# Routed expert tiles of 128 rows in split fp32r, or of 32 rows, four to a quad, in fp32

## What was changed

Tiles have 32 rows; at most 44 are needed, which are 11 quads. The four tiles of a quad (lanes) can belong to four experts. Each lane is a matmul with 32 stationary columns that writes its own 32 partitions of the bank, in plain fp32 without a split. Lane 0 reads its weights from `w_all`; those of lanes 1 and 2 are loaded again from DRAM by DMA, gate and up into two buffers in turn and down into one; those of lane 3 are copied out of `w_all`, gate and down by ScalarE and up by VectorE. The buffers `lane_gu[1]` lie where the shared expert's weights lay. The plan is computed on all 128 partitions, and a row's coefficient is picked with a compare and a sum.

```diff
+SLOTS = 32
+LANES = P // SLOTS
 TILES = (TOKENS * TOP + EXPERTS * (SLOTS - 1)) // SLOTS
+QUADS = -(-TILES // LANES)
 CAP = -(-TOKENS // SLOTS) * SLOTS
...
+        at_gu = [room(3 * 4 * GATE_UP) for _ in range(2)]
+        lane_gu = [stack(at_gu[b], *[(f"gate_up{b}_{j}", [P, GATE_UP], F32) for j in range(1, LANES)]) for b in range(2)]
+        sh_hi, sh_lo = stack(at_gu[1], ("sh_hi", [P, EXPERT_COLS], F32R), ("sh_lo", [P, EXPERT_COLS], F32R))
...
+        lane_down = stack(at_k, *[(f"down_{j}", [P, MT * HID], F32) for j in range(1, LANES)])
...
+            def load_rows(i):
                 if i >= XS:
                     sp.wait_ge(select_ready, i - XS + 1)
                     sp.wait_ge(coef_t_ready, i - XS + 1)
-                row = sp.value_load(tile_row[0:1, i:i + 1], min_val=0, max_val=ROWS - SLOTS)
-                sp.dma_start(xs[i % XS][:], x_rows[bass.ds(row, SLOTS)]).then_inc(d_xs[i % XS], 16)
+                for j in range(LANES):
+                    lane = slice(SLOTS * j, SLOTS * (j + 1))
+                    row = sp.value_load(tile_row[SLOTS * j:SLOTS * j + 1, i:i + 1], min_val=0, max_val=EXPERTS * CAP)
+                    sp.dma_start(xs[i % XS][lane], x_rows[bass.ds(row, SLOTS)]).then_inc(d_xs[i % XS], 16)
+
+            def lane_weights(i):
+
+                made = []
+                for j in (1, 2):
+                    e = sp.value_load(tile_expert[SLOTS * j:SLOTS * j + 1, i:i + 1], min_val=0, max_val=EXPERTS - 1)
+                    made.append(w_exp[bass.ds(e, 1)].rearrange("one p c -> p (one c)"))
+                return made
+
+            def load_gate_up(i, weights):
+                if i >= 2:
+                    sp.wait_ge(up_ps, i - 1)
+                for j in range(2):
+                    sp.dma_start(lane_gu[i % 2][j][:], weights[j][:, 0:GATE_UP]).then_inc(d_lane_gu[i % 2], 16)
+
+            def load_down(i, weights):
+                if i >= 1:
+                    sp.wait_ge(rows_ps, i)
+                for j in range(2):
+                    sp.dma_start(lane_down[j][:], weights[j][:, GATE_UP:]).then_inc(d_lane_down, 16)
+
+            load_rows(0)
+            lanes = [lane_weights(0)]
+            load_gate_up(0, lanes[0])
+            for i in range(1, XS):
+                load_rows(i)
+            lanes.append(lane_weights(1))
+
+            sp.wait_ge(downed, UNITS)
+            load_gate_up(1, lanes[1])
+            for i in range(QUADS):
+                if i + 2 < QUADS:
+                    lanes.append(lane_weights(i + 2))
+                    load_gate_up(i + 2, lanes[i + 2])
+                load_down(i, lanes[i])
+                if i + XS < QUADS:
+                    load_rows(i + XS)
...
+            def lane_gate(i, at):
+                n = KH * MID
                 if i >= 2:
                     act.wait_ge(up_ps, i - 1)
-                copy(t_hi[b][:, matrix * n:(matrix + 1) * n],
-                     w_all[:, bass.ds(at + matrix * n, n)]).then_inc(tw_hi, 1)
-
-            def expert_of(i):
-                return act.value_load(tile_expert[0:1, i:i + 1], min_val=0, max_val=EXPERTS - 1) * EXPERT_COLS
-
-            def slots_high(i):
+                copy(lane_gu[i % 2][2][:, 0:n], w_all[:, bass.ds(at, n)]).then_inc(lane_gate_act, 1)
+
+            def lane_down_copy(i, at):
+                if i >= 1:
+                    act.wait_ge(rows_ps, i)
+                copy(lane_down[2][:], w_all[:, bass.ds(at + GATE_UP, MT * HID)]).then_inc(lane_down_act, 1)
...
-            def tile_low(i, matrix, e):
-                b, n = i % 2, KH * MID
-                dve.wait_ge(tw_hi, 2 * i + matrix + 1)
-                at = slice(matrix * n, (matrix + 1) * n)
-                nc.vector.tensor_tensor(t_lo[b][:, at], w_all[:, bass.ds(e * EXPERT_COLS + matrix * n, n)],
-                                        t_hi[b][:, at].bitcast(F32), ALU.subtract).then_inc(tw_lo, 1)
-
-            def coefficient(i, e):
-
-                dve.wait_ge(d_xs[i % XS], 16 * (i // XS + 1))
-                nc.vector.tensor_copy(coef_t[i % 2][:], xs[i % XS][:, bass.ds(e + AT_COEF, 1)]).then_inc(coef_t_ready, 1)
-
-            def slots_low(i):
-                dve.wait_ge(xe_h, i + 1)
-                nc.vector.tensor_tensor(xe_lo[i % 2][:].rearrange("p k t -> p (k t)"), bank_of_x(i),
-                                        xe_hi[i % 2][:].rearrange("p k t -> p (k t)").bitcast(F32),
-                                        ALU.subtract).then_inc(xe_l, 1)
+            def weights_of(i):
+
+                return dve.value_load(tile_at[3 * SLOTS:3 * SLOTS + 1, i:i + 1], min_val=0,
+                                      max_val=(EXPERTS - 1) * EXPERT_COLS)
+
+            def lane_up(i, at):
+                n = KH * MID
+                if i >= 2:
+                    dve.wait_ge(up_ps, i - 1)
+                nc.vector.tensor_copy(lane_gu[i % 2][2][:, n:2 * n], w_all[:, bass.ds(at + n, n)]).then_inc(lane_up_dve, 1)
...
+            def coefficient(i):
+
+                dve.wait_ge(d_xs[i % XS], 16 * LANES * (i // XS + 1))
+                if i >= 2:
+                    dve.wait_ge(h_mid_ready, i - 1)
+                nc.vector.scalar_tensor_tensor(own_coef[:], expert_ids[:], plan_e[:, i:i + 1],
+                                               xs[i % XS][:, AT_COEF:AT_TOK], ALU.is_equal, ALU.mult,
+                                               accum_out=coef_t[i % 2][:]).then_inc(coef_t_ready, 1)
...
-            def tile_product(i, matrix, dst):
+            def place_of(i):
+
+                return pe.value_load(tile_at[0:1, i:i + 1], min_val=0, max_val=(EXPERTS - 1) * EXPERT_COLS)
+
+            def lanes_product(dst, left, chunks, first, others):
+
+                for k in range(chunks):
+                    for j in range(LANES):
+                        lane = slice(SLOTS * j, SLOTS * (j + 1))
+                        last = nc.tensor.matmul(dst[lane], left(k)[:, lane], first(k) if j == 0 else others[j - 1](k),
+                                                start=(k == 0), stop=(k == chunks - 1), skip_group_check=True)
+                return last
+
+            def gate_or_up(i, matrix, dst, at):
                 b = i % 2
-                return product(dst, split(KH, (lambda k: xe_hi[b][:, k], lambda k: xe_lo[b][:, k]),
-                                          (lambda k: tile_weight(t_hi[b], matrix, k),
-                                           lambda k: tile_weight(t_lo[b], matrix, k))))
+
+                def piece(t):
+                    return lambda k: t[:, (matrix * KH + k) * MID:(matrix * KH + k + 1) * MID]
+
+                pe.wait_ge(lane_up_dve if matrix else lane_gate_act, i + 1)
+                return lanes_product(dst, lambda k: xe[b][:, k], KH,
+                                     lambda k: w_all[:, bass.ds(at + (matrix * KH + k) * MID, MID)],
+                                     [piece(t) for t in lane_gu[b]])
+
+            def down_rows(i, at):
+                b = i % 2
+
+                def piece(t):
+                    return lambda m: t[:, m * HID:(m + 1) * HID]
+
+                pe.wait_ge(lane_down_act, i + 1)
+                pe.wait_ge(d_lane_down, 32 * (i + 1))
+                return lanes_product(ps_rows, lambda m: hT[b][:, m * P:(m + 1) * P], MT,
+                                     lambda m: w_all[:, bass.ds(at + (GATE_UP + m * HID), HID)],
+                                     [piece(t) for t in lane_down])
...
+            pe.wait_ge(d_experts, 16 * EXPERTS)
+            places = [None] * QUADS
+            for i in range(QUADS + 2):
                 b = i % 2
-                if i < TILES:
-                    pe.wait_ge(xe_l, i + 1)
-                    pe.wait_ge(tw_lo, 2 * i + 1)
+                if i < QUADS:
+                    places[i] = place_of(i)
+                    pe.wait_ge(d_lane_gu[b], 32 * (i // 2 + 1))
+                    pe.wait_ge(xe_ready, i + 1)
                     if i >= 1:
                         pe.wait_ge(silu_t_ready, i)
                         pe.wait_ge(h_mid_ready, i)
                     else:
                         pe.wait_ge(silu_ready, UNITS)
                         pe.wait_ge(mid_ready, UNITS)
-                    tile_product(i, 0, ps_tgate).then_inc(gate_ps, 1)
-                    pe.wait_ge(tw_lo, 2 * i + 2)
-                    tile_product(i, 1, ps_tup).then_inc(up_ps, 1)
-                if 1 <= i <= TILES:
+                    gate_or_up(i, 0, ps_tgate, places[i]).then_inc(gate_ps, 1)
+                    gate_or_up(i, 1, ps_tup, places[i]).then_inc(up_ps, 1)
+                if 1 <= i <= QUADS:
                     pe.wait_ge(h_mid_ready, i)
-                    pe.wait_ge(xe_l, min(i + 2, TILES))
+                    pe.wait_ge(xe_ready, min(i + 2, QUADS))
                     for m in range(MT):
-                        last = nc.tensor.transpose(ps_hT[:, m * SLOTS:(m + 1) * SLOTS],
```

(150 more changed lines are left out.)

60 lines of the change are left out of this document (28 added, 32 removed).

## The computation

```python
logits = xt @ gate_w.T                                   # xt: 592 x 256
_, idx = jax.lax.top_k(logits + beta, K)                 # K = 2 of 8 experts
probs = jax.nn.sigmoid(jnp.take_along_axis(logits, idx, axis=-1))
c = jnp.zeros((B, E), xt.dtype).at[jnp.arange(B)[:, None], idx].add(probs)
g = jnp.einsum('bh,ehm->bem', xt, gate_proj_w)           # 256 -> 512
u = jnp.einsum('bh,ehm->bem', xt, up_proj_w)
h = jax.nn.silu(g) * u
eo = jnp.einsum('bem,emh->beh', h, down_proj_w)          # 512 -> 256
combined = jnp.einsum('beh,be->bh', eo, c)
...
return (combined + shared_out).reshape(B0, S0, H0)
```

## Baseline

| what | value |
|---|---|
| median of 3 runs | 252.19 us |
| the profiled execution's own time / its span | 253.0 us / 251.2 us |
| TensorE matmuls busy | 221.4 us (88%) |
| VectorE / ScalarE busy | 153.3 us (61%) / 123.2 us (49%) |
| DMA mean over the span | 112 GB/s |
| first and last matmul of `t_lo` with the rows | at 137.1 and 237.0 us |
| chain of waits, 137.04 to 140.03 us | the split copies `t_hi`, `t_lo` and their issue, no matmul |
| last down product | 243.05 to 244.94 us |
| granted TensorE clock from 137.6 us to the end | 0.99 |
| 34 `t_hi` copies on ScalarE / 34 `t_lo` subtractions on VectorE | 1.055 us / 1.221 us each |

### One profiled run, no edit

The page is one execution under the profiler, slowest core; times in us unless marked ns, Lnnn a source line. Parts: engine busy times, 40 slices in busy tenths (PEclk is TensorE's granted clock), DMA queues, the critical chain, the costliest instruction groups (busy, mean ns, idle before and its releaser), DMA issues.

```text
span 251.2 us, 3926 instructions
## 1 busy us (share of the span) xinstructions
PE 221.4 (88%) x1196; PEld 177.7 (71%) x1196; DVE 153.3 (61%) x383; ACT 123.2 (49%) x243; POOL 49.0 (19%) x68
## 2 busy tenths in 40 slices
PE   0679866899999997879899889999999999999992
PEld 0669844644544546879799678888888888888871
DVE  1487999642444478554745866666666666666412
ACT  5255555645443342413253766565566556655211
POOL 8376363300011138464400000000000000000000
PEclk9999999599999998668999999999999999999997
DMA  7999999997000017122012010000001000000002
GB/s 238 283 365 357 349 399 426 429 402 270 0 0 3 0 28 273 33 47 63 9 37 69 10 37 22 23 22 25 23 22 26 22 22 22 25 0 0 3 1 97
DMA packets 13786, 28.14 MB, mean 112 GB/s; under 512 B 2839, under 2 KB 11046, under 8 KB 12614
## 3 DMA queue, kind: packets, MB, share of 16 engines
q1 hardware_dynamic: 11622, 26.58, 30.0%
q0 software_dynamic: 2144, 1.32, 2.4%
HBM read 20.27 MB, written 7.60 MB: 111 GB/s over the span
## 4 chain that ended last, share of the span: by engine, by line
PE 76%; DVE 15%; issue 2%; DMA 2%; ACT 2%; SPq 1%; ACTq 0%; DVEq 0%
PE bank L1026 47%; PE bank L1166 8%; PE bank L1089 8%; PE bank L1266 3%; PE bank L1043 2%; DMA id_sb<-ident_in 2%; PE bank L1103 2%; PE bank L1110 2%; DVE heads L863 1%; PE bank L1074 1%; DVE k_own L879 1%; PE bank L1206 1%; PE bank L1139 1%; DVE heads L867 1%; DVE xn L766 1%
## 5 line engine op out<-in xcount | busy, mean ns | idle before, releaser
L788 DVE TENSOR_TENSOR t_lo<-w_all,t_hi 128x1024 fp32r<-128x1024 f32 x34 | 41.5, 1221 | 16.1 <-ACT t_hi L576 16.1
L576 ACT ACTIVATE t_hi<-w_all 128x1024 fp32r x34 | 35.9, 1055 | 5.5 <-issue 4.2
L1026 PE MATMUL bank<-w_all,hT 128*128 x136 | 32.2, 379 | 0.8 <-ACT hT L576 0.8
L1026 PE MATMUL bank<-t_hi,xe_hi 128*128 128x512 f32 x68 | 28.3, 416 | 0.9 <-DVE h L998 0.9
L1026 PEld LDWEIGHTS bank<-w_all,hT 128*128 128x128 f32 x136 | 24.8, 189 | 3.7 <-issue 1.0
L1026 PE MATMUL bank<-t_hi,xe_lo 128*128 128x512 f32 x68 | 26.9, 395 | 0.0
L1026 PE MATMUL bank<-t_lo,xe_hi 128*128 128x512 f32 x68 | 26.8, 395 | 0.0
L576 ACT ACTIVATE y_hi<-bank 128x256 fp32r<-128x256 f32 x17 | 6.5, 385 | 38.4 <-PE bank L1026 38.4
L1089 PE MATMUL bank<-select,y_hi 128*128 128x296 f32 x68 | 20.4, 320 | 1.4 <-DVE y_lo L1010 1.4
L1166 PE MATMUL bank<-probs,v_one 111*32 111x444 f32 x48 | 21.5, 549 | 0.0
L1010 DVE TENSOR_TENSOR y_lo<-bank,y_hi 128x256 fp32r<-128x256 f32 x17 | 7.2, 425 | 22.7 <-ACT y_hi L576 22.7
(11 more groups left out here) (172 smaller groups left out, 488.1 us busy)
## 6 DMA issues: line engine op xcount, KB each, us to landing
w_all<-w_exp_in SPq DMA_DIRECT2D x8, 1536.0 KB, 16.5
routed_rows<-zeros SPq DMA_DIRECT2D x1, 5576.0 KB, 25.9
xs<-routed_rows SPq DMA_DIRECT2D x17, 136.0 KB, 2.1
xraw<-x_in SPq DMA_DIRECT2D x6, 333.0 KB, 6.2
sh_raw<-w_sh_in SPq DMA_DIRECT2D x1, 1536.0 KB, 10.2
tok_raw<-w_tok_in SPq DMA_DIRECT2D x2, 384.0 KB, 3.9
out_dram<-result SPq DMA_DIRECT2D x2, 296.0 KB, 2.8
rest_raw<-w_qkv_in SPq DMA_DIRECT2D x1, 384.0 KB, 6.0
```

Source lines behind the costliest of these rows:

```text
L576: return nc.scalar.activation(dst, src, ACT.Copy)
L788: nc.vector.tensor_tensor(t_lo[b][:, at], w_all[:, bass.ds(e * EXPERT_COLS + matrix * n, n)], t_hi[b][:, at].bitcast(F32), ALU.subtract).t ...
L1026: last = nc.tensor.matmul(dst, left, right, start=(i == 0), stop=(i == len(pairs) - 1))
```

## Timing with the edit

Run time went up by 12.2%.

The kernel after takes 282.19 us (median of 4 runs, 281.74 to 285.47) beside 252.23 us before on the same chip: 1.122 times the time before, 95% interval 1.111 to 1.132. The profiled execution has a span of 280.2 us.

What follows compares the result with a forecast made beforehand. TensorE was taken to set the pace: eleven quads of 8.7 us are 96 us, plus 4, against 106, and the 2 to 3 us split-copy wait goes. Stated saving about 10 to 13 us; forecast 240 us, range 229 to 258.

Steps and rivals of the forecast that it cites:

- eleven quads of 8.7 us: Routed part after the change: about 8 us of TensorE plus 0.5 to 1 us of weight loading per quad, 96 us.
- 4 us at the start: Start of the routed part: 4 us added because the second quad's weights may load only when the shared expert is done.
- 106 us: Routed part before the change: seventeen tiles of 128 rows at 6.26 us each on TensorE.
- 2 to 3 us for the first split copies: Before the change: a wait for the first split copies, 2 to 3 us, which was to go.
- TensorE's part: Routed quads: four 32-column fp32 matmuls run at once; gate and up 3.6 us, down near 1.9, quad about 8.
- what was put on top for twice as many weight loads of the array: TensorE in a quad: an unsized allowance for twice as many weight loads, within the about 8 us.
- 17 tiles of 6.26 us: Routed part before: each 128-row tile takes TensorE 6.26 us with no gap between its pieces.
- The rival that was named: Routed quads: four lanes run only two at a time, quad 12.7 us, kernel about 285 us; slower given 0.20.
- the overlap of the weight loads: DMA in each quad: 3.3 MB in 8 us at 399 to 429 GB/s, mostly hidden, adding 0.5 to 1 us.

## Review

### Why the prediction was wrong

The prediction was 240 us (229 to 258); measured were 282.19 us. Its own terms do not add up to 240: eleven quads of 8.7 us and 4 us at the start, against 106 us, and 2 to 3 us for the first split copies are 9 to 10 us saved, about 243 us, where it says 10 to 13. That slip is 3 us of a miss of 42.

**The main cause.** TensorE waits for weights that the DMA brings: without these loads, all products kept (two lanes read weights at a fixed place of SBUF instead), the kernel takes 230.7 us. Of the 51.5 us between, 46.2 lie behind the first row load; up to there the two kernels do the same. Most of this is won back by the order of the loads alone, with not a byte less. A second buffer for the down weights gave 255.75 us, with 21 us of the difference in the quads and the tail; together with row loads issued by GpSimd 246.0 us. Half of the bytes with the one buffer kept gave about as much as the second buffer, 255.6 us: the bytes make the round trip of the buffer long, and the one buffer makes TensorE wait for it. What is left from 246.0 to 230.7 us is mostly a DMA that is busy all the time at 389 GB/s (8.37 us a quad instead of 7.14).

**TensorE's part was right.** It was taken from two lanes of attention's value product, which took as long as one (0.94 and 0.93 us), that four lanes would run at once, with gate and up at 3.6 us, down at 1.9 us and a quad at about 8 us. Measured: 3.4 us, 1.75 us and 7.1 us a quad. The pieces alone add up to 7.15 us; what was put on top for twice as many weight loads of the array was not needed. Eleven quads of 32-row lanes against 17 tiles of 6.26 us are worth 22 us when no weights are loaded (252.6 to 230.7 us); 3.3 us of this lie ahead of the first row load, where the kernels do the same, so about 19 us are the quads' own. The rival that was named (four lanes run only two at a time, 285 us) gave nearly the measured time with a mechanism that is not there: the records of four lanes start together, 0.43 us from one group of records to the next.

**The step that failed** is the overlap of the weight loads: "mostly hidden ... so I add 0.5 to 1 us per quad and 4 us at the start". The bytes per quad (3.3 MB) were right, and so was the 8 us that they take at 400 GB/s. But that a transfer fits into a quad does not hide it. It has to be allowed to begin in time: the down load of a quad may be issued only after the down product of the one before, needs 7 to 7.7 us to land in most quads, with up to 2 MiB of gate and up weights ahead of it, and is followed by 2 to 3.6 us of product and SyncE's reads and issues. That is a ring of 10 to 12 us, and the nine quads from the second `silu_t` to the last took (258.6 - 166.1) / 9 = 10.3 us each instead of 8.7. The single buffer was seen, and was put at no more than 1 us a quad.

**The start was mis-sized.** 4 us were added. Counted from the first row load, the first `silu_t` (the activation that follows a quad's gate product, one per quad) came 4.9 us later than in the kernel without weight loads, and the second came 14.3 us behind it (4.8 us without the loads). The prediction did not look at the issuing queue: 16 row loads at 1.1 us each stand ahead of the second quad's weights, which went out at 154.6 us, though the shared expert that they also wait for was done at about 148.6 us; where GpSimd issued the rows and down had two buffers they were issued by 142.9 us. And the second quad's rows held up the last products of the shared expert for 5.0 us. They came 4.5 us later behind the first row load than without weight loads: 3.0 us because the reads and issues for the first quad's weights stand ahead of them in the queue, 1.5 us because they landed behind these weights (3.1 us from issue to landing instead of 1.6). With only these row loads moved to GpSimd the kernel took 266.3 us, 16 us less. Moving only the second quad's weights ahead of eight row loads gave nothing (283.5 us): TensorE's idle time in the ten quads stayed at 30.5 us, with the single down buffer in place, and its busy time grew by 5.3 us at a lower clock (0.86 instead of 0.92).

**The tail was left out.** Behind the last `silu_t` the kernel before needs 14.9 us and the kernel after 21.6 us; with two down buffers or without weight loads it is 15.7 us.

**The clock was left out.** While TensorE stood waiting, its granted clock fell: 0.70 from the first gate product (148.6 us) to the second `silu_t` (166.1 us) and 0.87 from 166 to 200 us, where the routed part of before had 0.99; that is, TensorE was at its lower level (1.2 of 2.4 GHz) for part of these stretches. In the windows of the kernel after (stretch, its length, then busy us and count of PE, PEld, DVE, ACT, POOL, then clock, DMA share, GB/s):

```profile
148.60:166.10 17.50, 8.93 (x55) 2.27 (x58) 1.93 (x5) 4.05 (x6) 0.00 (x0) 0.70 0.65 245
166.10:200.00 33.90, 27.90 (x246) 11.37 (x239) 7.52 (x19) 12.06 (x19) 0.00 (x0) 0.87 0.85 317
200.00:258.60 58.60, 42.85 (x453) 20.98 (x455) 14.40 (x36) 21.03 (x34) 0.00 (x0) 1.00 0.77 286
```

A down product in the second of these stretches took 3.61 us instead of 1.97, and it is part of the ring. But from 200 us on the clock is full, and the six quads up to the last `silu_t` still took (258.6 - 198.7) / 6 = 10.0 us each, so the clock adds to the loss and does not make it. What it costs by itself was not measured. An estimate from the windows: TensorE is busy for 76.5 us in the ten quads of the kernel after (clock 0.92) and for 69.8 us without weight loads (clock 1.00), so it has some 7 us at most in the 35.4 us that these quads lost.

### What to carry to other kernels

A transfer is hidden when it may start early enough, not when its bytes fit into the stage: for each load write down the event that allows it, add what is ahead of it in the queue, its own transfer and the consumer's time, and if that ring is longer than the stage, the ring is the pace. A second buffer for the smaller kind of weight load took the kernel from 282.2 to 255.8 us here (21.6 us of it behind the first row load), with not a byte less. Count also what the issuing engine needs for small loads with an address read from memory, and do not put them in the queue ahead of, or behind, large loads that something waits for.

### What the runs showed of the hardware that was not expected

- Four plain fp32 matmuls of 32 stationary columns in the four column groups ran as one: a record of 512 columns 0.43 us for all four, although each fp32 matmul leaves two records that use the same group one after the other. The Trainium skill, page "TensorE: Matmul & The Clock Gate", Part 3 on packing small matmuls, gives 2.38 times for three column tiles of 32 columns with 512 moving ones, without a data type. Against four lanes run one by one at the same 0.43 us this case has about 4 times; that is an estimate, for no run had the lanes one by one.
- A small load whose address comes from memory costs SyncE's queue 1.1 us, 0.32 us of it the issue; on GpSimd it was no faster (1.15 to 1.3 us from one to the next), but GpSimd had nothing else to do at that time.
- A 34 KB row load landed after 1.7 us (median) when the DMA was free, and after 3.4 us and up to 9.7 us when weights were on the way. The Trainium skill, page "DMA: Bandwidth & Descriptors", section "Anatomy of one DMA — SWDGE (gpsimd) path", puts the fixed cost of a DMA on GpSimd's path at about 2.0 us. The 1.7 us are of loads issued by SyncE, which is another path; where GpSimd issued the same loads the shortest landed after 1.9 us, which agrees.
